# One routing group of 32 token blocks instead of two (24 and 8) in two mixture-of-experts layers

**Profiler page.** One profiled execution on the slowest core, in us unless ns is written; L12 is line 12 of the kernel. 1 busy time (PEld: TensorE's weight loads), 2 busy tenths in 40 slices (PEclk: granted clock), 3 DMA queues, 4 the chain that ended last, 5 costly groups with the idle time before them and its releaser, 6 DMA issues. The chain is left out here.

```text
span 2887.1 us, 50993 instructions
## 1 busy us (share of the span) xinstructions
PE 2251.4 (78%) x18608; PEld 1465.8 (51%) x18608; DVE 1865.2 (65%) x3027; ACT 1336.0 (46%) x3123; POOL 1219.3 (42%) x1109
## 2 busy tenths in 40 slices
PE   5776788879688879847788877888587778767886
PEld 4665455563355654512222222278465557656664
DVE  5997777743677743477766677534257645438993
ACT  1111688853588863315555556666112357411211
POOL 3663666620466640112333332302524620639990
PEclk8998999979899979958986889899689989878996
DMA  1001200000100000112111021122200222200000
GB/s 38 1 1 43 63 2 2 2 9 0 34 2 2 1 9 0 51 34 67 38 38 56 23 74 31 57 77 79 85 23 14 77 71 66 72 23 1 1 1 30
DMA packets 88080, 93.51 MB, mean 32 GB/s; under 512 B 14204, under 2 KB 69662, under 8 KB 86814
## 3 DMA queue, kind: packets, MB, share of 16 engines
q1 hardware_dynamic: 59038, 63.30, 7.5%
q0 software_dynamic: 8192, 16.79, 2.0%
q10 hardware_dynamic: 20608, 10.23, 1.2%
HBM read 51.48 MB, written 38.40 MB: 31 GB/s over the span
## 5 line engine op out<-in xcount | busy, mean ns | idle before, releaser
L545 ACT ACTIVATE a_pr<-a_st 128x512 f32<-128x512 f32 (+1 forms) x512 | 267.0, 576 | 239.3 <-PE a_st L433 237.7
L672 DVE TENSOR_REDUCE a_tops<-a_ab 128x8 f32<-128x1024 f32 (+1 forms) x240 | 262.3, 1146 | 135.5 <-PE a_ab L332 132.1
L883 PE MATMUL a_ct_ps<-a_ident,a_pv 128*128 128x128 f32 x2048 | 259.5, 288 | 83.0 <-DVE a_pv L1009 83.0
L883 PEld LDWEIGHTS a_ct_ps<-a_ident,a_pv 128*128 128x128 f32 x2048 | 247.9, 201 | 112.4 <-DVE a_pv L1009 110.8
L2337 ACT ACTIVATE f0w_ex<-f0w_sv_ps,f0w_shift,f0w_rnorm 128x128 f32<-128x128 f32 x512 | 228.3, 467 | 70.0 <-DVE f0w_shift L2487 70.0
L332 PE MATMUL a_ab<-a_kx,a_qx 48*128 48x128 bf16 (+3 forms) x1152 | 162.7, 313 | 103.4 <-DVE a_tops L672 53.7
L433 PE MATMUL a_st<-a_qx,a_kx 51*128 51x512 bf16 (+3 forms) x768 | 204.3, 369 | 3.0 <-ACT a_pr L545 1.5
L616 POOL TENSOR_SCALAR_AFFINE_SELECT a_pr<-a_pr 128x512 f32<-128x512 f32 x128 | 81.2, 635 | 281.9 <-ACT a_pr L545 184.4
L2412 POOL TENSOR_TENSOR f0w_rnorm<-f0w_clipped,f0w_minus_half 128x16 f32<-128x16 f32 x64 | 188.5, 2945 | 22.4 <-DVE f0w_clipped L2447 22.2
L2419 POOL TENSOR_TENSOR f0w_ex<-f0w_ex,f0w_inv 128x512 f32<-128x512 f32 x128 | 133.0, 1039 | 114.4 <-DVE f0w_inv L2496 114.4
L978 POOL TENSOR_TENSOR a_prod<-a_qkv 128x2048 f32<-128x2048 f32 x32 | 144.0, 4504 | 70.9 <-ACT a_qkv L915 70.9
(11 more groups left out here) (362 smaller groups left out, 5552.2 us busy)
## 6 DMA issues: line engine op xcount, KB each, us to landing
a_stacked<-a_part SPq DMA_DIRECT2D x48, 256.0 KB
f_xin<-slots_x SPq DMA_DIRECT2D x36, 256.0 KB, 3.1
slots_y<-f_y ACTq DMA_DIRECT2D x36, 256.0 KB, 2.6
a_kx<-a_stacked SPq DMA_DIRECT2D x32, 192.0 KB, 3.7
a_qx<-a_stacked SPq DMA_DIRECT2D x32, 192.0 KB, 4.7
slots_x<-f0w_zeros SPq DMA_DIRECT2D x1, 3520.0 KB, 14.3
f1r_hall<-in_f_wall SPq DMA_DIRECT2D x1, 3088.0 KB, 10.3
f2r_hall<-in_f_wall SPq DMA_DIRECT2D x1, 3088.0 KB, 11.5
```

Source lines behind the costliest of these rows:

```text
L545: nc.scalar.activation(pr[:, i % PRS, e, at:CH], st[:, n % STB, 0:CH - at], ACT.Exp, scale=SCALE8).then_inc(exp_done, 1)
L672: nc.vector.tensor_reduce(out, ab[:, sl, :, 0:cols].rearrange("p j (a n) -> p j a n", n=P), AX.X, ALU.max).then_inc(ab_read["dve"], 1)
L883: mm = nc.tensor.matmul(ct_ps[:, 0:P], pv[:, i % 2, g].rearrange("p h d -> p (h d)"), ident[:], start=g == 0, stop=g == HEADS - 1)
```

**Old kernel.**

| | us |
|---|---|
| median of 3 runs | 2880.35 |
| range of these | 2870.37 to 2883.27 |
| the profiled execution | 2888.85 |
| its span | 2887.1 |
| busy: TensorE / VectorE / ScalarE / GpSimd | 2251.4 / 1865.2 / 1336.0 / 1219.3 |
| first routed layer: first gather, last gather begin at | 1995.6, 2074.4 |
| second routed layer: first gather, last gather begin at | 2468.6, 2547.5 |

**Computes.**

```python
x = x.reshape(b * s, d)
probs = jax.nn.softmax(x @ router_w.T, axis=-1)
topv, topi = jax.lax.top_k(probs, 2)
mask = jnp.zeros_like(probs).at[jnp.arange(n)[:, None], topi].set(1.0)
probs = probs * mask
probs = probs / (probs.sum(axis=-1, keepdims=True) + 1e-09)
g = jnp.einsum('nd,edf->nef', x, gate_w) + gate_b
u = jnp.einsum('nd,edf->nef', x, up_w) + up_b
h = jax.nn.silu(g) * u
expert_out = jnp.einsum('nef,efd->ned', h, down_w) + down_b
y = jnp.einsum('ne,ned->nd', probs, expert_out)
```

**Change tried.** All 32 blocks are one group, so there is one routing chain per layer, 71 tiles in place of 55 + 23 = 78, and every gather waits for the store of the last of them. The chunks of the combination, three of which stood between tiles, stand behind the last tile.

```diff
-    plan[-1] += [("proj", 0, 1), ("proj", 0, 0), ("values", 0, 0), ("logits", 0, 0), ("logits", 1, 0), ("first", 0, 0),
-                 ("first", 1, 0), ("second", 0, 0), ("count", 0, 0), ("second", 1, 0), ("count", 1, 0), ("place", 0, 0),
-                 ("owner", 0, 0), ("place", 1, 0), ("owner", 1, 0)]
+    plan[-1] += [("proj", 0, 1), ("proj", 0, 0), ("values", 0, 0), ("logits", 0, 0), ("first", 0, 0),
+                 ("second", 0, 0), ("count", 0, 0), ("place", 0, 0), ("owner", 0, 0)]
...
-GROUPS = [(0, 24), (24, 32)]
+GROUPS = [(0, 32)]
...
-    due = {n: FIRST[1] + 10 + 4 * n for n in range(3)}
     combine_after = {}
     for n in range(NCH):
-        combine_after.setdefault(due.get(n, TT - 1), []).append(n)
+        combine_after.setdefault(TT - 1, []).append(n)
```

**Outcome.** Change in run time: +0.97%.

The changed kernel takes 2907.85 us in the median of 15 runs (2893.0 to 2929.51), the kernel before 2883.27 us in the median of 15 (2862.29 to 2895.78). The ratio is 1.0097, with a 95% interval of 1.0075 to 1.0119: 22 to 34 us slower. The profiled execution after is the longest of its fifteen, with a span of 2927.8 us against 2887.1 us before, so the two traces are compared stretch by stretch and not by their spans.

A forecast was written before the change was run, and what follows sets the result against it. The prediction took the first gather's start plus 64 gathers of 1.25 us, issued by GpSimd, to set the end of each experts' stage. It summed 2880 + 18 + 21 - 8 - 6 = 2905 us, range 2890 to 2921 us.

The forecast's parts named there:

- GpSimd's issue of gathers, not TensorE, sets a stage's end: In both experts' stages, GpSimd issues 64 gathers at 1.25 us each without a gap; their first start sets the end.
- the number of tiles counts only through the first gather, and the seven saved tiles were hidden: Experts' stages: tiles matter only through the first gather's start; the seven saved ran under the gathers and give nothing back.
- How much later the gathers start: Experts' stages: about 12 tiles more before the first gather, at 1.45 and 1.70 us: some 18 and 21 us later.
- What one routing less gives back: Routing in both layers: 8 us back in the first (11 us chain less 3 us for larger operations), 6 us in the second.
- The prediction's rival: Second chain costs VectorE more in the second attention, some operations waiting on GpSimd: 11 and 16 us back, 2892 us; within 0.5%: 0.15.

**Why the prediction was right.**

- **The main cause** of the loss is that the first gather of each routed layer starts later, counted from the first weight copy of the experts' stage: by 15.4 us in the first layer and 27.7 us in the second, 43.1 us together. The two rows of 64 gathers behind it last 79 us whatever stands beside them. One routing less gives 11.7 us back, so 31 us are left by the traces, and 22 to 34 us by the interval of the measured ratio.
- **That GpSimd's issue of gathers, not TensorE, sets a stage's end.** Right. One gather starts every 1.25 us before and every 1.26 us after. With half of the gathers left out of the changed kernel the stretch fell from 79 to 39 us in both layers and the kernel took 2839.5 us, beside 2907.9 us of the changed kernel and 2876.4 us of the kernel before.
- **That the number of tiles counts only through the first gather, and the seven saved tiles were hidden.** Right. Before, the last result of the first layer was copied at 2035.2 us and the last gather started at 2074.4 us. With groups of 28 and 4 blocks, which have as many tiles and routings as before but a first gather that waits for eight more tiles, the time rose by 0.75% (0.50 to 1.00). With the gathers and the combination put behind the last of 78 tiles it rose by 2.57% (2.14 to 3.00), more than the change's 0.97%: the seven tiles are worth 23 us, but only where they stand before the first gather.
- **How much later the gathers start.** The forecast took twelve tiles at 1.45 us in the first layer and at 1.70 us in the second, and under one microsecond for a longer way through the last tile: 18 and 21 us. 15.4 and 27.7 us were measured. The term that was mis-sized is the way behind the last tile. Before, the first gather started 2.2 and 3.1 us behind the activation of the 60th tile; after, it starts 5.1 and 9.4 us behind that of the 71st, 2.9 and 6.3 us more, for VectorE still has the results of two batches to copy then. In the first layer these are two copies, in the second seven additions of the bias, 0.7 to 1.0 us apart. The first layer made up for it: the eleven tiles from the activation of the 60th to that of the 71st took only 14.2 us (the forecast's twelve count from the 59th), the last two of them 1.4 us, and the changed kernel reached its 60th tile 1.7 us sooner, mostly because the 56th came 1.3 us behind the 55th and no longer 2.6 us, at the seam of two groups. In the second layer the eleven tiles took 20.8 us, 1.89 us each. The forecast's 1.70 us came from two starts 6.81 us apart between which the results of a batch of three tiles are copied; the other batches have four, and four tiles take 7.49 us. So 18 us came near by errors that cancel.
- **What one routing less gives back.** 8 and 6 us were forecast, 4.2 and 7.5 us measured. In the first layer the small group's chain was put at 11 us, and it costs that: put back into the changed kernel it lengthens the stretch before the first maxima by 10.8 us. The term that was mis-sized is the price of the larger chain, 3 us by forecast and 6.6 us as the difference of these two measurements. The larger chain waits for TensorE's 32 score products before its first step (3.80 us, 0.42 us before) and for the 33 products of the count (4.10 us, 2.52 us before), besides 0.42 us in place of 0.36 us for most of its operations. In the second layer the forecast of 6 us is near by luck: put back, the small chain costs 16.5 us there, so some 9 us went to the larger chain (if the small one costs the same beside a chain of 24 blocks), and neither figure was worked out. The prediction's rival, that this chain costs 11 and 16 us since some of its operations wait on GpSimd, had the price of the chain right, but like the forecast not the price of the larger one.
- The errors of the terms partly cancel: the forecast added up to 25 us, the stretches of the two traces to 32 us, and the medians differ by 24.6 us. That forecast and medians agree to a microsecond is luck, since a stretch with the same code varied by 19 us between single executions. The direction, the cause and a loss between 22 and 34 us do not hang on it.

**What to carry to other kernels.**

Where a row of equal transfers is issued one by one behind a stage, and nothing else takes longer, the stage ends a fixed rest behind the first transfer's start plus their number times the time of one. A change to the work ahead is then worth only what it moves the first start, and work that is saved behind that start, hidden under the transfers, is worth nothing. What stands between the last piece of work and the first transfer is counted step by step. A pace is read over several whole periods, not between two starts that may enclose an odd one, and the price of a merged chain includes its longer waits for the other engines.

**What the runs showed of the hardware that was not expected.**

Some of the routing's small operations took ten times their usual time. In the trace before, VectorE's timeline of the second layer's small chain, the routing of the group of 8 blocks:

```profile
2166.04 0.22 DVE L1266 TENSOR_REDUCE f2r_gates<-f2r_a 128x8 f32<-128x64 f32 x1
2166.29 2.09 DVE L1267 TENSOR_TENSOR f2r_m<-f2r_a,f2r_gates 128x64 f32<-128x64 f32 x1
2168.42 2.40 DVE L1268 TENSOR_TENSOR f2r_m<-f2r_m,all_rev 128x64 f32<-128x64 f32 x1
2170.85 0.22 DVE L1269 TENSOR_REDUCE f2r_top<-f2r_m 128x8 f32<-128x64 f32 x1
2171.10 2.02 DVE L1270 TENSOR_TENSOR f2r_hot<-f2r_m,f2r_top 128x64 f32<-128x64 f32 x1
2173.16 0.23 DVE L1297 TENSOR_TENSOR f2r_hotb<-f2r_hot 128x64 bf16<-128x64 f32 x1
```

And GpSimd's timeline beside it:

```profile
2165.95 2.35 POOL L1944 TENSOR_TENSOR a_kr<-a_kr,f2r_hall 128x1024 f32<-128x1024 f32 x1 [12.36 <-DVE f2r_hall L1986]
2168.38 2.35 POOL L1948 TENSOR_TENSOR a_kdec<-a_kr,a_dk 128x1024 f32<-128x1024 f32 x1
2170.69 2.35 POOL L1953 TENSOR_TENSOR a_qdec<-a_qr,a_dq 128x1024 f32<-128x1024 f32 x1
```

Each slow operation reads two operands from SBUF, starts behind the start of the GpSimd operation beside it and ends with it (2166.29 + 2.09 = 2168.38 us, 0.08 us behind GpSimd's 2165.95 + 2.35 = 2168.30 us); the reduction at 2170.85 us, which reads one, takes its usual 0.22 us beside a GpSimd operation. Together with two more at 2151.55 us (2.12 us) and 2207.46 us (2.51 us) five operations of the small chain took 11.1 us. In all four traces with a small chain, five of its operations in the second layer took 2.0 to 2.5 us; with the small chain put back into the changed kernel they took 11.1 us of the 16.5 us that it cost there. In both traces with one chain of 32 blocks no operation of the second layer's routing takes more than 0.7 us. That this is why one routing less gave 7.5 us there, and more than in the first layer, is likely but was not tried by itself. The Trainium skill, "SBUF — State Buffer", section "Who interferes with whom", says that a VectorE instruction with two SBUF inputs contends with a GpSimd instruction that reads SBUF, and that reductions do not contend on this chip. Its section "SBUF: two separate sides" says that whichever of two such instructions starts first blocks the other as long as it runs. The lines above agree: the three slow operations took 2.09, 2.40 and 2.02 us, the reduction between them 0.22 us.

The mean granted TensorE clock of the first layer's attention was between 0.79 and 0.84 in six profiled executions of the same work, and its length between 663.8 and 645.2 us, the longest and the shortest of them with the same code: 19 us, three quarters of the 24.6 us between the medians of this study. The figure is a mean over stretches at the clock's two levels, 1.2 and 2.4 GHz; when it fell and rose inside this stretch was not followed.
